# Experts' up products in plain 32-bit on two 64-row bands, with the normed tokens turned once

### What is the reference?

```python
x = x + y @ wo.T
flat = _rmsnorm(x, ln2_w).reshape(-1, Cx)                 # Cx = 64
probs = jax.nn.softmax(flat @ router_w.T, axis=-1)        # 8 experts
tp, ti = jax.lax.top_k(probs, TOPK)                       # TOPK = 2
tp = tp / (jnp.sum(tp, axis=-1, keepdims=True) + 1e-09)
weights = jnp.sum(tp[..., None] * jax.nn.one_hot(ti, NE), axis=1)
for e in range(NE):
    hh = jax.nn.silu(flat @ w1[e].T) * (flat @ w3[e].T)   # HID = 170
    out = out + weights[:, e:e + 1] * (hh @ w2[e].T)
return x + out
```

### What does the change do?

The up weights are used as they are, in plain 32-bit, and `xf` is now 128 x 512 with the 64 features of each half of the tokens on its own 64 rows. A unit is four matmuls (gate and up product, rows 0 to 63 and rows 64 to 127), 64 rows by 256 columns each; the two bands' results go to two neighbouring banks, the gate in the first 256 columns of both and the up product in the last 256. One semaphore step comes after the fourth, where there was one after each of the two products. The normed tokens are turned by two transposes for each half instead of four, and copied out once. The router's logits come from four products instead of eight, and their maximum and the shift by it are taken straight from PSUM on VectorE. The high and low parts of the up weights (ScalarE, GpSimd) and of the tokens are gone, and there are four gate buffers instead of three.

```diff
@@ PE: turning, router
+            def normed_to_features(g):
+                pe.wait_ge(sem("rms2_normed"), g + 1)
+                for u in (2 * g, 2 * g + 1):
+                    t = tp(PS[:, TURNED_BANKS[g][u % 2], (u % 2) * P:(u % 2 + 1) * P], h5n[:, u * P:(u + 1) * P], ident)
+                t.then_inc(sem("h5_turned"), 1)
-            def parts_to_features(g):
-                pe.wait_ge(sem("parts_ready"), g + 1)
-                for s in range(2):
-                    for u in (2 * g, 2 * g + 1):
-                        t = tp(PS[:, TURNED_BANKS[s][g], ...], parts[:, 2 * u + s]..., ident)
...
-                for t8 in range(8):
-                    u, s = t8 // 2, t8 % 2
-                    t = mm(PS[:, LOGITS_BANK, t8 * 2 * NE:(t8 + 1) * 2 * NE], xf[:, u // 2, s, (u % 2) * P:(u % 2 + 1) * P],
-                           router_parts[:, :, :].rearrange("q l e -> q (l e)"), start=True, stop=True)
+                for u in range(4):
+                    t = mm(PS[:, LOGITS_BANK, u * 2 * NE:(u + 1) * 2 * NE], xf[:, u * P:(u + 1) * P], router_s[:, :],
+                           start=True, stop=True)
@@ PE: units
-        UP_BANKS = ((2, 6), (1, 3), (0, 5))
+        UNIT_BANK = (5, 2, 0) * 7 + (5,)
...
-                if n >= UPBUF:
-                    pe.wait_ge(sem("hh_ready"), n - UPBUF + 1)
+                banks = (UNIT_BANK[n], UNIT_BANK[n] + 1)
+                if max(freed_at.get(bank, 0) for bank in banks) > 0:
+                    pe.wait_ge(sem("hh_ready"), max(freed_at.get(bank, 0) for bank in banks))
...
                 for v in range(2):
                     at = (2 * ch + v) * P
-                    up = PS[:, UP_BANKS[n % UPBUF][v], :]
-                    mm(up, up_hi[:, at:at + P], moving, start=True, stop=False)
-                    mm(up, up_lo[:, at:at + P], moving, start=False, stop=True).then_inc(sem("up_mm"), 1)
+                    for s in range(2):
+                        r = slice(HALF * s, HALF * s + HALF)
+                        t = mm(PS[:, UNIT_BANK[n] + s, v * HC:(v + 1) * HC], up_w[r, at:at + P], xf[r, g * HC:(g + 1) * HC],
+                               start=True, stop=True)
+                t.then_inc(sem("up_mm"), 1)
@@ ScalarE
-            def up_high(n):
...
-                act.wait_ge(sem("up_mm"), 2 * n + 1)
+                act.wait_ge(sem("up_mm"), n + 1)
@@ GpSimd
-                g_.tensor_tensor(up_lo[:, piece], up_w[:, piece], up_hi[:, piece].bitcast(F32), ALU.subtract).then_inc(sem("up_split"), 1)
-            pool.wait_ge(routed, 1)
-            pair("shift", "logits", spread("top"), ALU.subtract).then_inc(sem("logits_read"), 1)
@@ VectorE
-            high_part(0)
             normalised(0)
-            low_part(0)
             divide("att3", 7, 1, FH, FHD)
-            turned_copy(0)
+            turned_copy()
...
-                    v.reduce_sum(small["logits"][:, :, :], logit_parts, AX).then_inc(sem("logits_made"), 1)
+                    v.reduce_max(few["top"][:, :], logits, AX).then_inc(routed, 1)
...
-                    top_of("top", "logits").then_inc(routed, 1)
+                    v.tensor_tensor(small["shift"][:, :, :], logits, spread("top"), ALU.subtract).then_inc(sem("logits_read"), 1)
```

More of the change, by code:

```diff
@@ L45 @@
 CH = RESTS + NE
-UPBUF = 3
+GATES = 4
 def experts_of(chunk):
@@ L66 @@
 PACK_C = dict(aqk=P, av=P, centring=P, abq=1, abk=1, abv=D, beta=2, cosines=2 * N,
-              fq=P, fq_turned=P, fk=P, fk_turned=P, fv=2 * FKV * FHD, fo=P, router=NE, rope_cos=N, rope_sin=N,
+              fq=P, fq_turned=P, fk=P, fk_turned=P, fv=2 * FKV * FHD, fo=P, router=2 * NE, rope_cos=N, rope_sin=N,
               causal=2 * N, fhead_mask=FH // 2, rank=NE, ln1=1, pick=2 * NE, pick_rest=2 * RESTS * PER_REST)
@@ L106, in build @@
         up_w = sb("up_w", [P, 2 * CH * P])
-        up_hi = sb("up_hi", [P, 2 * CH * P], F32R)
-        up_lo = sb("up_lo", [P, 2 * CH * P], F32R)
         down_w = sb("down_w", [P, DOWN_AT[CH]])
@@ L193, in build @@
         h5n = normed
[L194 to L198, removed]
+        xf = sb("xf", [P, COLS])
+        h4_parts = sb("h4_parts", [P, 2, 2, HC], F32R)
+        router_s = sb("router_s", [P, 2 * NE])
+        gate = shared_f[:, 0:GATES * COLS].rearrange("q (k c) -> q k c", k=GATES)
         hh = shared_h[:, 0:CH * 2 * COLS].rearrange("q (c s t) -> q c s t", c=CH, s=2)
         small = {k: sb("r_" + k, [P, 8, NE]) for k in
-                 ("logits", "shift", "silu_minus", "silu_plus", "over_plus", "minus_exp", "rank1", "below1", "others", "more", "rank2",
+                 ("shift", "silu_minus", "silu_plus", "over_plus", "minus_exp", "rank1", "below1", "others", "more", "rank2",
                   "below2", "below", "chosen", "weights")}
@@ L210, in build @@
         pick_rest = sb("pick_rest", [P, 2 * RESTS, PER_REST * REST], F32R)
-        rest_spread = (shared_f[:, UPBUF * COLS:(UPBUF + 1) * COLS], up_w[:, 4 * COLS:5 * COLS])
-        spread_w = up_w[:, 0:4 * COLS].rearrange("q (k c) -> q k c", k=4)
+        rest_spread = (sb("rest_spread0", [P, COLS]), sb("rest_spread1", [P, COLS]))
+        spread_w = sb("spread_w", [P, 4, COLS])
         product = shared_x[:, 0:NE * COLS].rearrange("q (e c) -> q e c", e=NE)
@@ L255, in build, with up_result @@
         SCORE_BANKS = (6, 2)
-        TURNED_BANKS = ((1, 4), (3, 7))
-        UP_BANKS = ((2, 6), (1, 3), (0, 5))
-        DOWN_BANKS = (4, 3, 0, 5, 4, 3, 0, 5)
-        REST_SPREAD_BANKS = (0, 5, 2, 6, 1, 3)
+        TURNED_BANKS = ((1, 3), (4, 4))
+        UNIT_BANK = (5, 2, 0) * 7 + (5,)
+        DOWN_BANKS = (4, 3, 0, 1, 4, 3, 0, 1)
+        REST_SPREAD_BANKS = (0, 1, 5, 6, 2, 3)
         LOGITS_BANK = 4
         ROUTED_BANK = 7
-        SPREAD_BANKS = (7, 1, 7, 1, 2, 6, 1, 6)
-        FINAL_BANKS = (2, 6)
+        SPREAD_BANKS = (7, 2, 7, 2, 5, 6, 2, 6)
+        def up_result(n, v):
+            return PS[:, UNIT_BANK[n]:UNIT_BANK[n] + 2, v * HC:(v + 1) * HC]
+        FINAL_BANKS = (5, 6)
         REST_BANKS = (4, 7)
-        HIGH_AFTER = 3
-        PARTS_AT = 6
+        RESIDUAL_AT = 3
+        TURN_AT = 5
         ROUTE_AT = 7
@@ L639, in open3 @@
                 for n in range(2):
-                    mm(PS[:, 4 * g, 0:HC], ident_r[:, :], xf[:, g, n], start=(n == 0), stop=(n == 1), skip_group_check=True)
+                    mm(PS[:, 4 * g, 0:HC], ident_r[:, :], h4_parts[:, g, n], start=(n == 0), stop=(n == 1), skip_group_check=True)
             def output3(g):
@@ L647, in output3 @@
                 t.then_inc(sem("fo_mm"), 1)
-            def parts_to_features(g):
-                pe.wait_ge(sem("parts_ready"), g + 1)
-                for s in range(2):
-                    for u in (2 * g, 2 * g + 1):
-                        t = tp(PS[:, TURNED_BANKS[s][g], (u % 2) * P:(u % 2 + 1) * P], parts[:, 2 * u + s].rearrange("q l d -> q (l d)"), ident)
-                t.then_inc(sem("parts_turned"), 1)
+            def normed_to_features(g):
[3 more added lines that the diff above has]
+                t.then_inc(sem("h5_turned"), 1)
             scores3(0)
@@ L672, in _ @@
             stay_awake(2, 1)
-            parts_to_features(0)
+            normed_to_features(0)
             mixed_to_features("att3", 7, 1)
             def router_products():
-                pe.wait_ge(sem("router_made"), 3)
-                for t8 in range(8):
-                    u, s = t8 // 2, t8 % 2
-                    t = mm(PS[:, LOGITS_BANK, t8 * 2 * NE:(t8 + 1) * 2 * NE], xf[:, u // 2, s, (u % 2) * P:(u % 2 + 1) * P],
-                           router_parts[:, :, :].rearrange("q l e -> q (l e)"), start=True, stop=True)
+                pe.wait_ge(sem("router_made"), 1)
+                for u in range(4):
+                    t = mm(PS[:, LOGITS_BANK, u * 2 * NE:(u + 1) * 2 * NE], xf[:, u * P:(u + 1) * P], router_s[:, :],
+                           start=True, stop=True)
                 t.then_inc(sem("logits_mm"), 1)
@@ L689, in routes_to_rows @@
                 t.then_inc(sem("routes_turned"), 1)
[L691 to L696, removed]
+            pe.wait_ge(sem("up_scaled"), 3)
+            pe.wait_ge(sem("xf_by_vector"), 1)
+            pe.wait_ge(sem("xf_by_scalar"), 1)
+            freed_at = {}
             for n in range(2 * CH):
@@ L702, in _ @@
                     pe.wait_ge(sem("h45_ready"), 1)
-                if n == PARTS_AT:
+                if n == TURN_AT:
                     pe.wait_ge(sem("h45_ready"), 2)
-                    parts_to_features(1)
+                    normed_to_features(1)
                 if n == ROUTE_AT:
-                    half_ready(1)
+                    pe.wait_ge(sem("xf_by_scalar"), 2)
                     router_products()
@@ L710, in _ @@
                     routes_to_rows()
-                if n >= UPBUF:
-                    pe.wait_ge(sem("hh_ready"), n - UPBUF + 1)
-                moving = xf[:, g].rearrange("q s c -> q (s c)")
+                banks = (UNIT_BANK[n], UNIT_BANK[n] + 1)
```

(70 more changed lines are left out.)

### What did one profiled run look like?

The page is one execution under the profiler, slowest core; times in us unless marked ns, Lnnn a source line. Parts: engine busy times, 40 slices in busy tenths (PEclk is TensorE's granted clock), DMA queues, the critical chain, the costliest instruction groups (busy, mean ns, idle before and its releaser), DMA issues.

```text
span 113.6 us, 2205 instructions
## 1 busy us (share of the span) xinstructions
PE 100.9 (89%) x824; PEld 64.7 (57%) x827; DVE 77.6 (68%) x169; ACT 66.9 (59%) x128; POOL 47.7 (42%) x75
## 2 busy tenths in 40 slices
PE   5998987999999999988879888899999999999810
PEld 2344546466767746464559665687888775324400
DVE  0001526597988445595679974589589999999981
ACT  5003653986686954946488558467476667577140
POOL 7500016899998499004352073030012350827300
PEclk9999999999999999999999999999999999999996
DMA  3999994000000000000000000000000000000004
GB/s 107 382 378 419 434 417 189 0 0 0 0 6 0 3 0 3 6 0 0 0 3 6 0 0 6 0 0 0 0 0 6 0 0 0 0 3 0 0 0 92
DMA packets 2826, 6.99 MB, mean 61 GB/s; under 512 B 1280, under 2 KB 1408, under 8 KB 2688
## 3 DMA queue, kind: packets, MB, share of 16 engines
q1 hardware_dynamic: 2272, 6.72, 15.3%
q10 hardware_dynamic: 544, 0.13, 0.5%
HBM read 6.59 MB, written 0.26 MB: 60 GB/s over the span
## 4 chain that ended last, share of the span: by engine, by line
PE 73%; DVE 11%; ACT 9%; issue 3%; POOL 1%; ACTq 0%; DVEq 0%; POOLq 0%
PE PS L717 9%; PE PS L718 9%; PE PS L725 7%; PE PS L399 5%; PE PS L332 4%; PE PS L410 4%; PE PS L366 4%; PE PS L314 4%; PE PS L584 3%; PE PS L356 3%; PE PS L424 3%; PE PS L733 2%; ACT shared_f L818 2%; DVE shifted L1276 1%; PE PS L381 1%
## 5 line engine op out<-in xcount | busy, mean ns | idle before, releaser
L717 PE MATMUL PS<-xf,up_hi 128*128 128x512 f32 x44 | 17.8, 405 | 0.2 <-DVE xf L1433 0.2
L718 PE MATMUL PS<-xf,up_lo 128*128 128x512 f32 x44 | 17.3, 394 | 0.0
L1485 DVE TENSOR_TENSOR shared_h<-PS,shared_f 128x512 f32<-128x512 f32 x22 | 15.0, 683 | 3.4 <-ACT shared_f L997 3.1
L997 ACT ACTIVATE shared_f<-PS 128x512 f32<-128x512 f32 x22 | 13.1, 596 | 6.4 <-PE PS L718 6.3
L804 ACT ACT_TABLE_LOAD x9 | 11.5, 1283 | 0.9 <-PEq L1702 0.7
L1274 DVE TENSOR_REDUCE top<-PS 128x8 f32<-128x512 f32 x12 | 8.3, 688 | 2.2 <-PE PS L399 1.9
L717 PEld LDWEIGHTS PS<-xf,up_hi 128*128 128x128 f32 x44 | 8.3, 188 | 2.2 <-issue 0.4
L718 PEld LDWEIGHTS PS<-xf,up_lo 128*128 128x128 f32 x44 | 8.3, 188 | 1.8
L1276 DVE TENSOR_TENSOR shifted<-PS,top 128x512 f32<-128x512 f32 x12 | 8.3, 691 | 0.4
L1095 POOL TENSOR_SCALAR up_w<-up_w,pack_a_sb 128x896 f32<-128x896 f32 (+1 forms) x3 | 8.0, 2671 | 0.0
L725 PE MATMUL PS<-shared_h,down_w 128*64 128x512 f32 x32 | 7.8, 605 | 0.0
(11 more groups left out here) (208 smaller groups left out, 214.2 us busy)
## 6 DMA issues: line engine op xcount, KB each, us to landing
shared_x<-x_dram SPq DMA_DIRECT2D x3, 512.0 KB, 7.1
up_w<-pack_d_dram SPq DMA_DIRECT2D x1, 1408.0 KB, 11.3
shared_x<-x_dram SPq DMA_DIRECT2D x2, 576.0 KB, 4.1
pack_c_sb<-pack_c_dram SPq DMA_DIRECT2D x1, 796.5 KB, 12.8
shared_x<-x_last_dram SPq DMA_DIRECT2D x2, 288.0 KB, 5.5
pack_b_sb<-pack_b_dram SPq DMA_DIRECT2D x1, 455.0 KB, 8.5
down_w<-pack_e_dram SPq DMA_DIRECT2D x1, 352.0 KB, 13.0
pack_a_sb<-pack_a_dram SPq DMA_DIRECT2D x1, 162.0 KB, 5.5
```

The costliest lines, as they stand in the source:

```text
L717: mm(up, up_hi[:, at:at + P], moving, start=True, stop=False)
L718: mm(up, up_lo[:, at:at + P], moving, start=False, stop=True).then_inc(sem("up_mm"), 1)
L997: f(gate[:, n % UPBUF, :], PS[:, UP_BANKS[n % UPBUF][0], :], ACT.Silu).then_inc(sem("gated"), 1)
L1485: v.tensor_tensor(hh[:, ch, :, g * HC:(g + 1) * HC], PS[:, UP_BANKS[n % UPBUF][1], :].rearrange("q (s c) -> q s c", s=2), gate[:, n % UPBU ...
```

### What were the times without the change?

| | before |
|---|---|
| median of 3 runs | 115.31 us |
| span of the profiled execution | 113.6 us |
| PE busy | 100.9 us (89%) |
| PE weight load busy | 64.7 us (57%) |
| VectorE (DVE) busy | 77.6 us (68%) |
| ScalarE (ACT) busy | 66.9 us (59%) |
| GpSimd (POOL) busy | 47.7 us (42%) |
| chain that ended last | PE 73%, DVE 11%, ACT 9%; lines 717 and 718 together 18% |
| two up matmuls, lines 717 and 718 | 17.8 and 17.3 us busy, 44 each |
| up stage | 72.5 us (first matmul) to 96.4 us (last `hh`) |

### What was predicted before the run?

TensorE was taken to set the up stage's pace. Terms -1.6 (units), -0.3 (transposes, router), -1.0 (earlier start), +0.4 (late Silu), +1.6 (stops) gave -0.9 us, from 115.3 to 114.4 us, range 112.8 to 115.9.

### Faster or slower?

The edit cost 1.4% of the run time.

The changed kernel takes 117.07 us (median of four runs, 116.33 to 117.43) beside 115.25 us of the kernel before (four runs). The ratio is 1.0144, 95% interval 1.0095 to 1.0194: slower by 1.1 to 2.2 us, where 0.9 us less was forecast. The profiled execution's span is 114.5 us, before 113.6.

A forecast was written before the change was run, and what follows sets the result against it.

The forecast's parts named there:

- unit cost, 0.93 to 0.86 us: Up stage: four matmuls per unit become eight 64-row records, 0.93 to 0.86 us, freeing 1.6 us over 22 units.
- four pieces of full-row work between the units (fewer transposes, shorter router): Up stage on TensorE: two transposes fewer and the shorter router free about 0.3 us, an estimate.
- the 1.6 of all waits: Up stage: TensorE stops when multiplies are delayed by residual, router and ScalarE's small operations; estimated 1.6 us in sum.
- waits for banks (late multiplies): Up stage: three bank pairs hide 2.58 us against a 2.5 us round trip, so any delayed multiply stops TensorE.
- up stage starts earlier: Way into the up stage: high and low parts go, copies halve; first up matmul about 1.0 us earlier.
- last multiply later behind the last matmul: End of up stage: Silu starts only after the whole unit, so the last `hh` comes 0.4 us later.
- what follows it: After the last multiply: VectorE's own work, which moves with it; no term in the sum.
- The strongest way to the other side: Up stage: round trips 0.3 us beyond what banks hide, units 0.98 us, 115.9 us total; slower by over 1%: 0.12.
- the splitting of the weights on ScalarE and GpSimd had cost nothing: Weight splitting by ScalarE and GpSimd lies beside TensorE's chain, so removing it gives nothing.

### Why was the prediction wrong?

The forecast was 114.4 us, 0.9 below the kernel before, and the changed kernel took 117.07 us, slower by 1.4% (1.0 to 1.9). The main cause of the measured time: TensorE waits for 2.1 us in the up stage that it did not wait before, and half of that is one stop. It turns the second half's normed tokens ahead of the sixth unit, into the PSUM bank that VectorE's residual still has to read, and waits 1.03 us. With the turn one unit later, and the copy of its result ahead of the next Silu, the kernel took 115.59 us, the kernel before within its uncertainty (ratio 1.0027, 0.9992 to 1.0061). The second cause, and the step by which the forecast missed most: changing between 64-row and full-row matmuls took 1.2 us, where the forecast had 0.3 us freed at those places. That is nearly the whole gain of the cheaper units.

Point by point, in single traces, from the first up matmul to the first one of the last unit (21.80 us before, 23.63 after), and around it:

| term | forecast | measured |
|---|---|---|
| unit cost, 0.93 to 0.86 us | -1.6 | -1.4 (21 x 0.068) |
| four pieces of full-row work between the units (fewer transposes, shorter router) | -0.3 | +1.2 (2.2 us before, 3.4 after) |
| wait of the turn for the residual | inside the 1.6 of all waits | +1.0 |
| router's wait for ScalarE's copy | inside it | +0.2 |
| waits for banks (late multiplies) | inside it | +0.9 (four waits) |
| up stage starts earlier | -1.0 | -1.0 |
| last multiply later behind the last matmul | +0.4 | +0.4 |
| what follows it | 0 | +0.1 |

The measured terms add up to +1.4 us, and the traces stand 1.35 us apart once a 0.45 us difference among the patch matmuls of the first 6 us is taken out. The runs show +1.8 (1.1 to 2.2). The rest isn't shown to be of the up stage: three small multiplications of VectorE, 45 us ahead of it, took 0.9 us in some traces of such kernels and 2.3 in others, and the stage then began 0.8 us later.

- Right: a unit of four matmuls with 64 rows and 256 columns costs 0.865 us (forecast 0.86, from two rows of other stages). The start came 1.0 us earlier, and the last multiply ends 2.50 us after the start of the last unit, where it was 2.09.
- The step that failed most, 1.5 us of the 2.3 us between forecast and traces: "two transposes and the shorter router free about 0.3 us". Every piece of full-row work between banded units, that is units on 64 rows (a product for the attention, the turn, the router, the turn of the routes), pays for two changes of shape, and the forecast had none. Adding one transpose ahead of each of four units cost 0.46 us apiece in the changed kernel and 0.10 in the kernel before, so 0.36 is the way there and back. Four of these pieces stand in the up stage: 4 x 0.36 = 1.4 us, of which the shorter turn and router gave 0.2 back. The Trainium skill states it in "TensorEngine Tiling (Array Packing)", section "Key Properties": changing the tiling mode, and not just the tile, drains TensorE. This trace agrees as far as it shows a stop at the change: the next piece comes 0.2 us late on the way out of the bands, and the rest of the 0.36 falls on the way in.
- The step with the largest single stop: waits of 1.6 us, called an estimate and summed over "the residual, the router and ScalarE's small operations". They came to 2.1 us, so the term was 0.5 short, and half of the 2.1 was a single wait that could have been read from the diff. The turn moved from ahead of unit 6 to ahead of unit 5, while the residual stayed behind the fourth multiply; both use bank 4. In the trace before, the residual ended at 78.49 and the turn's loads started at 78.54, with TensorE busy with unit 5 until then, so there was no room to move it forward by a unit, and faster units made that room smaller still. Writing the turn to another bank, so that it need not wait for the residual, took 1.0 us off (116.09 us; 0.9 in the trace). The residual and the loads of the turn in the kernel before:

```profile
78.07 0.42 DVE L1436 TENSOR_TENSOR attended<-PS,h 128x256 f32<-128x256 f32 x1
...
78.54 0.46 PEld L653 LDWEIGHTS PS<-pack_a_sb,parts 128*128 128x128 f32 x4 [0.18 <-DVE attended L1436]
```

- The waits for banks were foreseen (a unit's products, Silu and multiply take 2.5 us, and three pairs of banks hide 2.6), but they came only where a multiply was late: four times, 0.09 to 0.42 us, 0.86 in all. Filling the turn's wait left them exactly as they were. The strongest way to the other side that the forecast named, every unit at 0.98 us because Silu and multiply slow down in strides, didn't happen: they took 597 and 682 ns, as before, and eight units in a row ran at 0.865. Its sum was off too: 0.3 us over the 2.58 that three units hide makes 0.96 us a unit, and 0.7 us over the stage instead of 1.1, and with that 115.4 us instead of the 115.9 that is also the upper end of the range.
- Right: the splitting of the weights on ScalarE and GpSimd had cost nothing. It fell away (GpSimd's busy time went from 47.7 to 40.6 us), and from 6 us to the input of the up stage the starts of TensorE that were compared kept one distance, 0.45 us, to the trace before.

Not tried: taking the 0.9 us of waits for banks away. Signalling the gate's half before the whole unit would let ScalarE read a bank that TensorE is still writing. The Trainium skill, in "PSUM — Partial Sum Buffer", section "PSUM bank collisions raise a hardware error", says that two engines on one bank at once raise an error and give wrong data; no run here shows that.

### What carries over to other kernels?

When a change makes one engine's stream shorter, every wait in it that was only just met becomes a stop: list the semaphores the engine passes in that stretch, and for each the slack in the trace before, most of all where the diff moves one forward. A PSUM bank that one stage reads and another rewrites is such a wait, and another bank takes it away. Work on 64-row bands should come in long runs: here one excursion to full rows cost 0.36 us more than among full-row units, which eats the 0.068 us that each of five units had gained. So count such pieces before the gain is added up. And where a kernel's times fall into two groups, set a trace against one of the same group: here the groups stood 0.9 us apart, as much as the change had been forecast to gain.

### What did the runs show of the hardware?

- A matmul of plain 32-bit operands, 64 rows by 256 columns, stands as two records, and two bands run side by side: the records of the two bands start less than 0.01 us apart and a pair follows every 0.216 us, and a single such record of full rows also takes 0.216 us. Four such matmuls, 128 x 1,024 results, took 0.865 us at a granted clock of 1.00, the level of 2.4 GHz. The two-part form in rounded 32-bit needed 0.93 us for the same results.
- One transpose of full rows between banded units moved the next unit by 0.46 us, and between full-row units by 0.10 us.
- ScalarE's Silu and VectorE's multiply over 2 x 256 columns in two neighbouring banks took 597 and 682 ns, over 512 columns in one bank 596 and 683 ns.
- VectorE's three multiplications of 128 x 256 beside GpSimd's scaling of the up weights took 0.88 to 0.90 us in four traces and 2.30 to 2.38 us in three; in the three, two of the multiplications took 1.0 to 1.1 us instead of 0.35. What decides it stays open.
